# Cross-attention kernel: normalisations on GpSimd, row copies on ScalarE, one whole subtraction, and the lower part of the queries by a product with minus identity

### What does this kernel compute?

```python
def _norm(x):
    m = jnp.mean(x, axis=-1, keepdims=True)
    s = jnp.sqrt(jnp.mean((x - m) ** 2, axis=-1, keepdims=True))
    return (x - m) / (s + EPS)

def _attention(x, src, dist, bias, Wq, Wk, Wv, Wo, Wth, bth, Wto, bto):
    q = jnp.einsum('bfd,dnh->bfnh', x, Wq) * H ** (-0.5)
    k = jnp.einsum('btd,dnh->btnh', src, Wk)
    v = jnp.einsum('btd,dnh->btnh', src, Wv)
    hbias = jax.nn.relu(dist[..., None] @ Wth + bth)
    qs_bias = (hbias @ Wto + bto)[..., 0]
    logits = jnp.einsum('btnh,bfnh->bnft', k, q)
    logits = logits + bias + qs_bias[:, None]
    w = jax.nn.softmax(logits, axis=-1)
    out = jnp.einsum('bnft,btnh->bfnh', w, v)
    return jnp.einsum('bfnh,nhd->bfd', out, Wo)
...
for i in range(L):
    y = _attention(_norm(x), ...)
    x = x + y
    y = jax.nn.relu(_norm(x) @ Wf1[i] + bf1[i]) @ Wf2[i] + bf2[i]
    x = x + y
```

### Which lines change?

Both normalisations of a step are done on GpSimd, with a power of -1 in place of the reciprocal, the one of the query rows ahead of head 11's cast and the one of the feed-forward rows behind head 4's subtraction. The copies of the transposed rows (x_t, f_t) go to ScalarE. The subtraction of the lower part of the probabilities is one instruction of 2048 columns with one semaphore, and the first half of VectorE's reduction waits for it too. The lower part of the queries: TensorE adds the product of minus identity and the upper part onto the queries in ps_m, and ScalarE copies the difference. The semaphore waits follow. Left out of the diff are the new tile, the constants and the semaphores' names.

```diff
@@ -41,11 +41,11 @@
 
 
 SMALL = {
-    FIRST: {0: "v", 2: "v", 4: "v", 5: "a", 7: "a", 8: "v", 9: "a", 11: "a", 12: "v", 13: "a", 15: "a"},
-    MID: {0: "v", 1: "v", 2: "v", 3: "v", 4: "v", 5: "a", 6: "v", 7: "a", 8: "v", 9: "a", 10: "a",
-          11: "a", 12: "v", 13: "a", 14: "v", 15: "a"},
-    LAST: {0: "v", 1: "v", 3: "v", 5: "a", 6: "v", 7: "a", 9: "a", 10: "a", 11: "a", 13: "a", 14: "v",
-           15: "a", 17: "v", 19: "v", 20: "v", 21: "a", 22: "v"},
+    FIRST: {0: "a", 2: "a", 4: "a", 5: "a", 7: "a", 8: "a", 9: "a", 11: "a", 12: "a", 13: "a", 15: "a"},
+    MID: {0: "a", 1: "v", 2: "a", 3: "v", 4: "a", 5: "a", 6: "a", 7: "a", 8: "a", 9: "a", 10: "a",
+          11: "a", 12: "a", 13: "a", 14: "v", 15: "a"},
+    LAST: {0: "a", 1: "v", 3: "v", 5: "a", 6: "a", 7: "a", 9: "a", 10: "a", 11: "a", 13: "a", 14: "v",
+           15: "a", 17: "v", 19: "v", 20: "a", 21: "a", 22: "v"},
 }
 QUERY_SLOTS = (4, 8, 12, 0)
 LAST_SLOTS = 23
...
@@ -228,7 +229,6 @@
         def turn(kind, s, j, lower):
 
             if lower:
-                sp.wait_ge(lower_first, at(s, NH, j + 1))
                 sp.wait_ge(lower_part, at(s, NH, j + 1))
             else:
                 if kind != FIRST or j >= 4:
...
@@ -288,15 +288,22 @@
             pool.wait_ge(upper_part, at(s, NH, j + 1))
             if kind != FIRST or j >= 2:
                 pool.wait_ge(lower_turned[j % 2], at(s, 8 * NH, 16 * (j // 2)))
-            for lo, done in ((0, lower_first), (T // 2, lower_part)):
-                hi = lo + T // 2
-                pool.tensor_tensor(part[:, j % 2, 1, lo:hi], probs[:, j % 2, lo:hi], part[:, j % 2, 0, lo:hi],
-                                   ALU.subtract).then_inc(done, 1)
-
-        def root(w, n):
+            pool.tensor_tensor(part[:, j % 2, 1, :], probs[:, j % 2, :], part[:, j % 2, 0, :],
+                               ALU.subtract).then_inc(lower_part, 1)
+
+        n_norm = [0]
+
+        def norm(w, n, src, dst, ready):
 
             pool.wait_ge(mom_ready[w], n)
-            pool.tensor_tensor(sd[:, w:w + 1], mom[:, w, 1:2], half[:, 0:1], ALU.pow).then_inc(sd_ready[w], 1)
+            pool.tensor_tensor(sd[:, w:w + 1], mom[:, w, 1:2], half[:, 0:1], ALU.pow).then_inc(norm_step, 1)
+            pool.wait_ge(norm_step, n_norm[0] + 1)
+            pool.tensor_scalar(sd[:, w:w + 1], sd[:, w:w + 1], NORM_EPS, None, ALU.add).then_inc(norm_step, 1)
+            pool.wait_ge(norm_step, n_norm[0] + 2)
+            pool.tensor_tensor(rs[:, w:w + 1], sd[:, w:w + 1], half[:, 3:4], ALU.pow).then_inc(norm_step, 1)
+            pool.wait_ge(norm_step, n_norm[0] + 3)
+            n_norm[0] += 3
+            pool.tensor_scalar(dst[:, :], src, mom[:, w, 0:1], rs[:, w:w + 1], ALU.subtract, ALU.mult).then_inc(ready, 1)
 
         def add_pair(s, p):
 
...
@@ -321,10 +328,9 @@
             if kind == FIRST:
                 for n in range(QUARTERS):
                     diagonal(0, n)
-                root(0, 1)
             for j in range(NH):
                 if j == 11 and s + 1 < STEPS - 1:
-                    root(0, s + 2)
+                    norm(0, s + 2, x_all[:, (s + 2) % B, :], x_n, xn_ready)
                 if j == 0 and kind != FIRST:
                     add_pair(s - 1, 5)
                     base(s - 1)
...
@@ -335,16 +341,18 @@
                 if j in (8, 10, 12, 14):
                     add_pair(s, (j - 6) // 2)
                 upper_of(kind, s, j)
+                lower_of(kind, s, j)
+                if j == 0 and kind == FIRST:
+                    norm(0, 1, x_all[:, 1, :], x_n, xn_ready)
                 if j == 4 and kind != FIRST:
-                    root(1, s)
-                lower_of(kind, s, j)
+                    norm(1, s, x_mid[:, :], f_n, fn_ready)
                 if j == 10 and s + 2 < STEPS:
                     pool.wait_ge(mask_loaded, at(s, 16, 48))
                     pool.tensor_scalar(mask[:, :], mask[:, :], gw(s + 2, 3 * K), Q_UP, ALU.add, ALU.mult).then_inc(mask_ready, 1)
             if kind == LAST:
                 add_pair(s, 5)
                 base(s)
-                root(1, s + 1)
+                norm(1, s + 1, x_mid[:, :], f_n, fn_ready)
 
         steps(body)
 
...
@@ -359,10 +367,10 @@
         def scores(kind, s, j, h):
 
             if h == 0 and j == 12:
-                pe.wait_ge(small_out_v, small_count(kind, s, 0, "v"))
+                pe.wait_ge(small_out_a, small_count(kind, s, 0, "a"))
             elif h == 0 and j % 4 == 0 and kind != FIRST:
 
-                pe.wait_ge(small_out_v, small_count(kind_of(s - 1), s - 1, j + 4, "v"))
+                pe.wait_ge(small_out_a, small_count(kind_of(s - 1), s - 1, j + 4, "a"))
             bcol = (s % B) * T
             if kind == LAST and h == 1:
 
...
@@ -433,11 +441,20 @@
                 pe.wait_ge(w_score_in, 16 * ((s + 1) // B))
             if j == 4:
 
-                pe.wait_ge(small_out_v, small_count(kind, s, 2, "v"))
+                pe.wait_ge(small_out_a, small_count(kind, s, 2, "a"))
             for i in range(4):
                 mm = pe.matmul(ps_m[:, i * 128:(i + 1) * 128], w_score[:, 4 * group + i, :], x_t[:, :],
-                               start=True, stop=True)
+                               start=i == 0, stop=True, skip_group_check=True)
             mm.then_inc(small, 1)
+
+        def take_off_upper(kind, s, j):
+
+            if kind == FIRST and j == 0:
+                pe.wait_ge(minus_ready, 1)
+            pe.wait_ge(upper_ready, at(s, 4, 1 + sorted(QUERY_SLOTS).index(j)))
+            group = QUERY_SLOTS.index(j)
+            pe.matmul(ps_m[:, :], minus[:, :], q_t[:, 0, 4 * group:4 * group + 4, :].rearrange("p n f -> p (n f)"),
+                      start=False, stop=True, skip_group_check=True).then_inc(upper_off, 1)
 
         def small_product(kind, s, j):
             if j not in SMALL[kind]:
...
@@ -476,6 +493,8 @@
                 mix(kind, s, 2 * j)
                 if kind != LAST and j < QUARTERS:
                     add_quarter(s, j)
+                if j - 1 in QUERY_SLOTS and j - 1 in SMALL[kind]:
+                    take_off_upper(kind, s, j - 1)
                 if j < NH - 1:
                     scores(kind, s, j + 1, 0)
                 elif j == NH - 1 and kind != LAST:
...
@@ -529,12 +548,15 @@
                     ins = act.activation(hid_t[:, c * 128:(c + 1) * 128], ps_m[:, c * 128:(c + 1) * 128],
                                          ACT.Relu, bias=bf1_t[:, lo + c:lo + c + 1])
                 ins.then_inc(small_out_a, 1)
+            elif j in (2, 6, 20):
+                act.activation((x_t if j == 2 else f_t)[:, :], ps_m[:, 0:128], ACT.Copy).then_inc(small_out_a, 1)
             else:
                 scaled_pair(kind, s, j)
 
         def body(kind, s, par):
             more = kind != LAST
             if kind == FIRST:
+                act.activation(minus[:, :], ident[:, :], ACT.Copy, scale=-1.0).then_inc(minus_ready, 1)
                 unit_of(kind, s, par, 0)
             for j in slots(kind):
                 if more:
...
@@ -550,6 +572,11 @@
 
                     act.wait_ge(mixing, at(s, PAIRS, (j - 5) // 2 + 1))
                     act.activation(mix_t[:, :], ps_u[:, 0:256], ACT.Copy).then_inc(mix_out, 1)
+                if j - 1 in QUERY_SLOTS and j - 1 in SMALL[kind]:
+                    group = QUERY_SLOTS.index(j - 1)
+                    act.wait_ge(upper_off, at(s, 4, 1 + sorted(QUERY_SLOTS).index(j - 1)))
+                    act.activation(q_t[:, 1, 4 * group:4 * group + 4, :],
+                                   ps_m[:, :].rearrange("p (n f) -> p n f", n=4), ACT.Copy).then_inc(small_out_a, 1)
                 if j < NH:
 
                     act.wait_ge(max_ready, at(s, NH, j + 1))
...
@@ -569,14 +596,6 @@
         def settle():
 
             dve.wait_ge(dve_step, done[0])
-
-        def normalise(w, src, dst, ready):
-            chain(dve.tensor_scalar(rs[:, w:w + 1], sd[:, w:w + 1], NORM_EPS, None, ALU.add))
-            settle()
-            chain(dve.reciprocal(rs[:, w:w + 1], rs[:, w:w + 1]))
-            settle()
-            dve.tensor_scalar(dst[:, :], src, mom[:, w, 0:1], rs[:, w:w + 1],
-                              ALU.subtract, ALU.mult).then_inc(ready, 1)
 
         def moments_of(w, rows):
 
...
@@ -624,8 +643,6 @@
         def negative_maximum(s, par, j, h, lo):
 
             if h == 0 and (s or j >= 2):
-                dve.wait_ge(lower_first, at(s, NH, j - 1))
-            elif s or j >= 2:
                 dve.wait_ge(lower_part, at(s, NH, j - 1))
             dve.wait_ge(scored, at(s, 2 * NH, 2 * j + 1 + h))
             if h == 0 and (s or j):
...
@@ -640,20 +657,10 @@
 
         def take(kind, s, j):
 
-            if j in (2, 6, 20):
-                dve.wait_ge(small, small_count(kind, s, j))
-                dve.tensor_copy((x_t if j == 2 else f_t)[:, :], ps_m[:, 0:128]).then_inc(small_out_v, 1)
-            elif j in (14, 22):
+            if j in (14, 22):
```

(35 more changed lines are left out.)

### Where does the old version spend its time?

One profiled execution on the slowest core, in us unless ns is written; L12 is line 12 of the kernel. 1 busy time (PEld: TensorE's weight loads), 2 busy tenths in 40 slices (PEclk: granted clock), 3 DMA queues, 4 the chain that ended last, 5 costly groups with the idle time before them and its releaser, 6 DMA issues. The chain is left out here.

```text
span 2197.2 us, 34414 instructions
## 1 busy us (share of the span) xinstructions
PE 1962.5 (89%) x12305; PEld 1295.9 (59%) x12305; DVE 1938.9 (88%) x2911; ACT 1777.6 (81%) x1721; POOL 1778.8 (81%) x1025
## 2 busy tenths in 40 slices
PE   3769899999999999999999999989998999987779
PEld 3745555565656565655655565656565656655567
DVE  6989999999999999999999999999999999842541
ACT  5879888998989898988998898989898889742343
POOL 3438989999999889998999899989899898996200
PEclk8679999999999999999999999999999999998789
DMA  6739898999999989989898989999898989886300
GB/s 209 275 108 172 153 185 165 182 167 196 173 183 182 173 174 162 188 168 185 161 195 159 189 164 182 168 179 185 171 193 161 187 140 175 154 163 116 87 1 6
DMA packets 1100894, 359.03 MB, mean 163 GB/s; under 512 B 1075310, under 2 KB 1087284, under 8 KB 1092404
## 3 DMA queue, kind: packets, MB, share of 16 engines
q1 hardware_dynamic: 1096316, 356.61, 81.9%
q10 hardware_dynamic: 4408, 0.22, 0.1%
HBM read 75.47 MB, written 12.85 MB: 40 GB/s over the span
## 5 line engine op out<-in xcount | busy, mean ns | idle before, releaser
L503 ACT ACTIVATE unit<-side,gw_all 128x2048 f32<-128x2048 f32 x480 | 1003.1, 2090 | 169.1 <-DVE ps_g L600 165.9
L293 POOL TENSOR_TENSOR part<-probs,part 128x1024 f16<-128x1024 f32 x512 | 1111.3, 2192 | 20.7 <-DMA probs_t<-part 1.7
L600 DVE SCALAR_TENSOR_TENSOR ps_g<-unit,gw_all,ps_g 128x1536 f32<-128x1536 f32 x450 | 937.0, 2082 | 0.0
L404 PE MATMUL ps_u<-probs_t,ctx_h 128*128 128x256 f16 x6144 | 759.6, 274 | 47.8 <-DMA probs_t<-part 47.6
L381 PE MATMUL ps_s<-ctx_t,q_t 128*128 128x512 f16 x2976 | 730.2, 382 | 62.7 <-DVE tops L638 60.4
L404 PEld LDWEIGHTS ps_u<-probs_t,ctx_h 128*128 128x128 f16 x6144 | 598.8, 98 | 239.2 <-issue 78.7
L638 DVE CUSTOM_DVE_ANT_0 probs<-ps_s,bias 128x1024 f32<-128x1024 f32 x496 | 605.2, 1220 | 32.8 <-issue 24.7
L284 POOL CAST part<-probs 128x2048 f16<-128x2048 f32 x256 | 484.4, 1892 | 123.0 <-ACT probs L556 119.2
L381 PEld LDWEIGHTS ps_s<-ctx_t,q_t 128*128 128x128 f16 x2976 | 271.6, 98 | 475.2 <-DVE tops L638 179.0
L556 ACT ACTIVATE probs<-probs,negmax 128x2048 f32<-128x2048 f32 x256 | 510.3, 1993 | 39.1 <-DVE negmax L674 38.9
L417 PE MATMUL ps_g<-unit,diag 128*128 128x512 f32 x450 | 232.4, 598 | 10.7 <-DVE ps_g L600 10.7
(11 more groups left out here) (199 smaller groups left out, 1405.8 us busy)
## 6 DMA issues: line engine op xcount, KB each, us to landing
side<-in_fside_BxSxS SPq DMA_DIRECT2D x16, 1024.0 KB, 7.4
mask<-in_mask_Bx1x1xS_ff SPq DMA_DIRECT2D x16, 1024.0 KB, 6.7
ctx_h<-ctx_parts SPq DMA_DIRECT2D x15, 1024.0 KB, 6.4
probs_t<-part SPq DMA_TRANSPOSE x512, 4.5
ctx_parts<-ctx_h SPq DMA_DIRECT2D x4, 1024.0 KB, 6.6
score_weights<-w_score SPq DMA_DIRECT2D x4, 1024.0 KB, 4.4
value_weights<-w_value SPq DMA_DIRECT2D x4, 1024.0 KB, 4.8
w<-in_L_ffn_w SPq DMA_DIRECT2D x16, 256.0 KB
```

What stands on the lines that cost most here:

```text
L293: pool.tensor_tensor(part[:, j % 2, 1, lo:hi], probs[:, j % 2, lo:hi], part[:, j % 2, 0, lo:hi], ALU.subtract).then_inc(done, 1)
L404: mm = pe.matmul(out, ctx_h[:, of % 2, c_part, k, :], probs_t[:, pair % 2, p_part, k, :, :].rearrange("p h f -> p (h f)"), start=k == 0 an ...
L503: act.activation(unit[:, m % 2, :], side[:, lo:lo + T], ACT.Relu, scale=gw(to, k), bias=gw(to, K + k)).then_inc(unit_ready, 1)
L600: dve.scalar_tensor_tensor(out=bias[:, 1 - par, :] if m == K - 1 else ps_g[:, 0:hi], in0=unit[:, m % 2, 0:hi], scalar=gw(s + 1, 2 * K + m) ...
```

### How fast was the old version?

| | |
|---|---|
| time, median of 3 (lowest to highest) | 2198.34 us (2197.49 to 2204.91) |
| profiled execution: time, span | 2199.02 us, 2197.2 us |
| busy over the span: TensorE, VectorE, ScalarE, GpSimd | 89%, 88%, 81%, 81% |
| granted TensorE clock, share of full speed | 0.964 |
| busy from 400 to 1700 us: TensorE, VectorE, ScalarE, GpSimd | 1214.61, 1262.47, 1163.11, 1198.88 us |
| busy share of the DMA engines in that stretch | 0.92 |
| VectorE in that stretch: steps to the root's reciprocal 3.3 + 3.6, f_n 3.8, copies of x_t and f_t 3.4 + 3.1 | 17.2 us |
| GpSimd, one root | 554 ns |

### What was predicted before the run?

A ring over two heads, closed by the whole subtraction, was to bind: 113.8 us for eight passes, plus 2.3 and about 2, gives 118.1 us a step against 117, about 15 us more over 14 steps: 2212 us, range 2172 to 2246.

### Faster or slower?

The kernel now needs 2.9% more time.

The changed kernel takes 2262.76 us (median of 4, 2261.45 to 2266.17) against 2198.57 us (median of 4). The ratio is 1.0288, with a 95% interval of 1.0265 to 1.0311. The profiled execution took 2263.8 us, its span is 2261.9 us. From the first reduction of the first step to that of the last, a mean step takes 121.4 us where it took 117.2: 15 steps of 4.2 us are 63 of the 64 us.

A forecast was written before the change was run, and what follows sets the result against it.

The forecast's parts named there:

- VectorE is the bound and falls to some 111 us a step: Cross-attention steps: VectorE, busy 1262.5 of 1300 us, about 117 us a step, loses 5.7 us a step, down to some 111.
- The ring of 14.2 us a pass: Reduction of head j+2 waits for all of head j's subtraction: 14.2 us per two heads, eight passes 113.8 us.
- ScalarE's four second copies: Second copies of the queries, just before the exponential on odd heads: 0.58 us each, 2.3 us together.
- Mask and normalisation ahead of head 11's cast, 2 us: GpSimd before head 11's cast: mask 1.98, root 0.55, rest of normalisation estimated 1.5 us; loss beyond idle time about 2 us.
- TensorE's products fit into its gaps: TensorE's products with minus identity, for the lower part of the queries, fit into its gaps; nothing added to the sum.
- The strongest way to the other side: The ring has more slack than one pass shows: about 115 us a step, 2170 us; faster by over 0.5% had 0.24.

### Why was the prediction right in direction and mechanism, and far too small?

The forecast was 2212 us (range 2172 to 2246), 14 us above the kernel before, with a chance of 0.49 for slower by over 0.5%; the measured time is 64 us above it.

The main cause. With the subtraction in one instruction, the reduction of head j+2 may not start before all of head j's subtraction has ended. This closes a ring over two heads: reduction, bias addition, ScalarE's unit, exponential, GpSimd's cast and subtraction, and the reduction again. With the two halves put back and all else of the change kept, the kernel takes 2210.78 us in place of 2262.76: 52 of the 64 us. In the changed kernel's trace the reduction of a head starts 0.04 us after GpSimd's subtraction ends in most passes on the odd heads. VectorE, from which 5.7 us of work a step were taken, waits 106.6 us of 1300 ahead of its reductions, and 100.5 us of that, in 76 waits, end at most 0.12 us after a subtraction.

Point by point (a pass is the time from the first reduction of a head to that of the head after next, a median over steps):

- "VectorE is the bound and falls to some 111 us a step": near, but it is no longer the bound. It is busy 109.3 us of a step that now takes 121.4. The 111 took 5.7 us from a step's whole length, 117 us; VectorE was busy 113.8 us of it, which would have left 108.
- The ring of 14.2 us a pass, closed by the whole subtraction: right. An undisturbed pass takes 14.11 us, eight of them 112.9 us against 113.8 forecast.
- ScalarE's four second copies, those of the lower part of the queries just ahead of the exponentials of heads 1, 5, 9 and 13, 2.3 us a step: about right. The passes from heads 5 and 9 take 14.61 and 14.60 us, 0.5 us each, 2.0 in all.
- Mask and normalisation ahead of head 11's cast, 2 us: mis-sized. That pass takes 17.06 us, 2.95 more than an undisturbed one. For the normalisation without its root the sum had an estimate of 1.5 us that no row stood behind; the last step alone takes 0.80 us on GpSimd, and the four operations end to end some 2.4 us, 1.9 more than the root.
- What hangs on that delay was not in the sum: the next pass, from head 13, takes 1.06 us more than others with a second copy. TensorE had stood for 3.23 us waiting for VectorE's reduction. In the step shown below, the six score products behind that wait took 2.74 us where they take 1.46, at a granted clock of 0.51 (nearly all of the stretch at 1.2 GHz and not 2.4), and the twelve products behind them 1.93 in place of 1.47, so the product with minus identity came late and ScalarE waited 0.69 us for it. The steps differ, and that shows the clock as the cause: in ten of the 13 steps with a wait of 3.1 to 3.6 us there, the granted clock fell to 0.67 to 0.74 over the 5.25 us behind it and the pass took 15.30 to 15.68 us; in the other three it stayed at 1.00 and the pass took 14.6. With the normalisation moved to head 14 the wait is some 0.8 to 1.2 us and the pass 14.60. The forecast that TensorE's products fit into its gaps holds elsewhere and failed here.
- The lengthened subtraction at the end of a step, beside VectorE's addition of the first unit, was not in the sum either: 6.01 us in place of 4.09, and the pass from head 15 takes 1.98 us more than an undisturbed one. It stood in the trace before the change too, as two halves of together 6.16 us in place of 4.24. There it did no harm: the reduction of head 1 began at 1089.84, before the second half had ended. The sum used the 4.24 us of one typical pass for all. From the kernel before:

```profile
1084.72 6.16 POOL L293 TENSOR_TENSOR part<-probs,part 128x1024 f16<-128x1024 f32 x2
...
1089.84 1.22 DVE L638 CUSTOM_DVE_ANT_0 probs<-ps_s,bias 128x1024 f32<-128x1024 f32 x1
```

- The passes from heads 1 and 3, where VectorE's own order ends last, take 14.95 and 14.46 us; the first has a second copy, and beyond it they add 0.7 us that the sum left out.

So the step that failed is the sum of the loads on the ring: the forecast added 113.8 for eight passes, 2.3 and 2.0 to 118.1 us a step, and the trace has 112.9 + 2.0 + 2.95 + 1.06 + 1.98 + 0.7 = 121.6. One typical pass was measured and multiplied; the passes that differ were not looked up one by one. The changed kernel from head 11 on, in two views. First the stretches around the wait (length, busy us of PE, PEld, DVE, ACT and POOL, TensorE clock, DMA share, GB/s), then TensorE's and ScalarE's rows behind it in the timeline:

```profile
1092.00:1095.30 3.30, 0.11 (x1) 0.00 (x0) 1.24 (x4) 1.81 (x2) 3.30 (x3) 1.00 0.57 105
1095.30:1098.00 2.70, 2.66 (x7) 0.99 (x8) 2.25 (x1) 0.41 (x1) 2.62 (x2) 0.51 1.02 191
```

```profile
1095.34 2.74 PE L389 MATMUL ps_s<-ctx_t,q_t 128*128 128x512 f16 x6 [3.23 <-DVE tops L655]
...
1097.87 1.93 PE L412 MATMUL ps_u<-probs_t,ctx_h 128*128 128x256 f16 x12
...
1100.50 0.38 PE L456 MATMUL ps_m<-q_t,minus 128*128 128x512 f16 x1
...
1100.91 0.60 ACT L578 ACTIVATE q_t<-ps_m 128x512 f16<-128x512 f32 x1 [0.69 <-PE ps_m L456]
```

The strongest way to the other side, that the ring has slack which GpSimd's order absorbs, is refuted: moving only the normalisation of the query rows from head 11 to head 14 gave 2233.72 us, 29 us less. A kernel that leaves the mask out of the first unit's addition, so that VectorE reads one operand from SBUF there and not two, took 2238.64 us, 24 us less, with a subtraction of 4.09 us. Making the lower part of the queries on VectorE again gave 2250.78 us, 12 us less. These gains don't add up: the two halves gave 52 us and the later normalisation 29, and both together 58.

Why the relief of VectorE is worth nothing even without the whole subtraction. That subtraction alone, in the kernel before, costs only 0.7% (2216.02 us); the rest of the change alone costs 0.5% (2210.78 us); together they cost 2.9%. With the halves, VectorE is busy 1199.77 of 1300 us and GpSimd 1220.68; part of the work has moved to the engine that feeds the transposes, and VectorE waits 49.8 us for scores and 30.7 us for the subtraction. With the halves and the normalisation at head 14 the kernel takes 2204.84 us, level with the one before (ratio 0.9997 to 1.0038). Whether GpSimd's order or the transposes and TensorE hold that version was not separated: GpSimd is busy 94% and the DMA engines' share is 0.92, and no run took one of them alone away.

The Trainium skill, in Perfetto Trace Analysis, section Optimizing Scalar/DVE Operations, says that where ScalarE and VectorE are not saturated but cause bubbles on other engines, breaking up instructions may let work be completed sooner. The trace agrees for GpSimd: two halves take 4.24 us and one whole 4.09, and the shorter form is the one that costs 52 us here.

### What carries over to other kernels?

Before an instruction is merged, list who waits for its first part: a semaphore that fires halfway can be the only thing that keeps a double-buffered loop open. Here 0.15 us saved on the engine put the second half, some 2.1 us, into the loop. When a loop between engines becomes the bound, walk all its passes in the old trace and add up what each one carries, down to the odd ones at a step's end; work that was free behind another bound, like the lengthened subtraction here, can be charged in full there. And before work is moved off the fullest engine, look whether the engine that receives it releases that same engine.

### What did the runs show of the hardware?

- VectorE's addition with both operands in SBUF held up GpSimd's operations and was held up by them: the addition (2.35 us otherwise) took 3.61 us beside a cast, and the subtraction behind it 6.01 in place of 4.09 us; with one operand in PSUM both had their usual lengths. The Trainium skill, SBUF — State Buffer, section Who interferes with whom, says that a VectorE instruction with two SBUF inputs contends with a GpSimd instruction that reads SBUF, and that the port pair the two engines share is an exclusive lock. The trace agrees: the subtraction is 1.92 us longer, and the 2.07 us from its start to the addition's end are nearly that.
- A normalisation of 128x128 is four dependent operations and about 2.4 us on GpSimd (0.57, 0.23, 0.56 and 0.80 us with the gaps), where in the kernel before VectorE's last step alone took 0.35 us in four steps and 2.05 or 2.06 us in eleven. In one of the four GpSimd was idle, in the other three the halves of a subtraction were under way, so what lengthens it was not separated.
